# Deformable convolution block: samples contracted once per round over four batches instead of once per tile

## The chip, the cores and the metric

The kernel runs on one core of a Trainium2 chip (trn2). The metric is the device time of one execution in microseconds (us). The kernel before took 514.3 us, the median of three executions (513.63 to 515.12). TensorE is called PE, VectorE DVE, ScalarE ACT, GpSimd POOL and SyncE SP, as in the rows.

## The reference

The input `x` is (4, 32, 32, 32) in fp32: 4 batches, 32 channels, a map of 32 by 32. Four residual blocks follow each other, each on the normalised map (32 groups of one channel, so each channel of each batch has its own mean and variance):

```python
x = x + _L0_conv_ref(_gn(x), ...)   # deformable convolution, 8 groups of 4 channels
x = x + _L1_conv_ref(_gn(x), ...)   # deformable convolution with a mask
x = x + _L2_conv_ref(_gn(x), ...)   # plain 3x3 convolution
x = x + _L3_conv_ref(_gn(x), ...)   # deformable convolution
```

The change is in the first block, the front of which makes the offsets; its samples come from an enlarged second map `feat_s`:

```python
offset, mask = om[:, :144].reshape(B, 8, 9, 2, H, W), sigmoid(om[:, 144:]).reshape(B, 8, 9, H, W)
py = offset[:, :, :, 0] + ky + row          # 8 groups, 9 taps, every pixel
px = offset[:, :, :, 1] + kx + column
val = _bilinear(fg, py, px) * mask          # 4 channels of each group
out = einsum('bgtchw,goct->bgohw', val, dcn_w.reshape(8, 4, 4, 9)) + dcn_b
return relu(out) + feat_arm
```

## The kernel before, in words

**The samples of block 1.** The 4096 pixels (4 batches of 1024) are 32 tiles of 128 pixels, a tile being four rows of one batch; two tiles are a step, so there are 16 steps. Bilinear weights are hats, max(0, 1 - |distance|). For each step ACT and PE make the column hats of the *next* step (distances as matmuls with `SELB`, L1217; ACT takes them out of PSUM with an absolute value, L524, and makes the hats, L532), and POOL and ACT the row hats (L383, L538, L544, L393). For each tile PE then multiplies column hats with the map: six groups k = 0 to 5 (two halves of the channels times three rows of taps) of three fp32 matmuls of 160 columns, `products` (L1221 to L1234). The groups go through four PSUM banks (`Z_BANK`). DVE multiplies each bank by the row hats (L826, six per tile) and sums over the rows with two reduces (L838) into `VAL`; POOL adds halves for the second of them (L400).

**The contraction.** `VAL` of a tile, 128 pixels by 288 (8 groups, 9 taps, 4 channels), is transposed by PE in three chunks of 96 (`transposes`, L1236 to L1242), copied from PSUM to `VALT` by ACT (`values`, L547 to L551), and multiplied with `wt` (`contract`, L1244 to L1250: three fp32 matmuls, the samples as the stationary operand, 32 columns of weights moving). DVE adds the 128x32 result to `YACC` (`add_result`, L855 to L859). PE issues the transposes of the *previous* tile after the group k = 2 of a tile, and the contraction of the previous tile after k = 5, so a tile's samples pass PE, DVE, PE and ACT while the next tile is under way.

An fp32 matmul of the program stands in the trace as two matmuls and two weight loads; PE runs its instructions strictly in the order of the program.

**The order of the loops.** On PE and DVE the loop over batches is the outer one, four times over pairs of steps (L1260, L1261; L870, L871), so a body holds four tiles. ACT and POOL loop over pairs of steps (L572, L415). A flag `far` makes further passes when offsets are large; here there is one pass.

**The end of block 1.** After the last tile PE transposes and contracts it, then turns `YACC` (pixels on partitions) into the map's layout, batch and channel on partitions, by eight transposes (L1293 to L1299) and keeps itself busy with idle matmuls (`keep_warm`, L1170). ACT takes the relu with bias into `RES` in two halves of 512 columns (L655), DVE adds each half to `X` and takes its statistics (L960, L750), and `normalise` (L752) begins block 2: mean and variance (L754), the root on ACT (L505), and the shifted copies from which PE convolves the offsets of block 2 (`conv`, L1302 to L1316). That convolution is written as matmuls of 32 output columns in four column groups of one bank, a batch each.

**The front.** POOL zeroes buffers with memsets (L339, L356 to L361) beside DVE's small casts and the copy `UP4` (L906 to L911), which PE's `columns` (L1176) waits for.

```python
        VALT = sb("VALT", [CHUNK, NCHUNK * PT])
        YACC = sb("YACC", [P, TILES_B * (B + 1) * C])
def values(event):
    act.wait_ge(S0["t_ready"], SEED + event + 1)
    act.wait_ge(S0["w_ready"], SEED + event)
    nc.scalar.copy(VALT[:, :], T_BANK[0:CHUNK, 0:NCHUNK * PT]).then_inc(S0["vt_done"], 1)
def transposes(event, val0, vpar):
    pe.wait_ge(s["val_ready"], SEED + val0)      # both reduces of the previous tile
    pe.wait_ge(s["vt_done"], SEED + event)
```

Of the kernel before, what the change touches and what calls it, by code (L numbers as in the profile page):

```python
# [23 lines left out]
B, C, H, W = 4, 32, 32, 32  # L24
HW = H * W
P = B * C
# [3 lines left out]
K = 3  # L30
# [37 lines left out]
GROUPS = ((0, 1), (2, 3), (4, 5), (6, 7, 8))  # L68
NEEDS = [1 + [c in g for g in GROUPS].index(True) for c in ((k * K + K - 1) * SPX // 512 for k in range(HALVES * K))]

# [21 lines left out]
def build(nc, A, out):  # L92
# [7 lines left out]
    with ExitStack() as ctx:  # L100
# [25 lines left out]
        def later(offset, cols):  # L126
# [30 lines left out]
                 for n in range(2)]  # L157
# [18 lines left out]
        VALT = sb("VALT", [CHUNK, NCHUNK * PT])  # L176


        YACC = sb("YACC", [P, TILES_B * (B + 1) * C])
# [77 lines left out]
                  "half_sum", "val_ready", "t_ready", "vt_done", "w_ready", "y_done", "y_zero", "res_mm", "x_done", "x_added")  # L257
# [9 lines left out]

        xnb_zero, fc_zero, hat_zero = sem("xnb_zero"), sem("fc_zero"), sem("hat_zero")
# [57 lines left out]
        def _(pool):  # L326
# [30 lines left out]
            nc.gpsimd.memset(YACC[:, :], 0.0).then_inc(S0["y_zero"], 1)  # L357
# [3 lines left out]
            nc.gpsimd.memset(XR[:, :, 1:H + 1, 0:W:W - 1], 0.0).then_inc(border_zero, 1)  # L361

# [122 lines left out]
        def _(act):  # L485
# [61 lines left out]
            def values(event):  # L547

                act.wait_ge(S0["t_ready"], SEED + event + 1)
                act.wait_ge(S0["w_ready"], SEED + event)  # L550
                nc.scalar.copy(VALT[:, :], T_BANK[0:CHUNK, 0:NCHUNK * PT]).then_inc(S0["vt_done"], 1)  # L551

            def sample():
                act.wait_ge(S0["flag_ready"], 1)
                far = act.value_load(FLAGI[0:1, 0:1], min_val=0, max_val=1)
                with act.Fori(0, far * (NWIN - 1) + 1) as v:
                    fill0 = act.snap(v * (STEPS + 1))
                    done0 = act.snap(v * (TILES * 6))
                    event0 = act.snap(v * (TILES + 1))

# [11 lines left out]
                    with act.Fori(0, STEPS // 2) as i:  # L572
                        for u in range(2):
                            step = 2 * i + u
# [5 lines left out]
                            values(event0 + step * STEP)  # L580
# [6 lines left out]
                            values(event0 + step * STEP + 1)  # L587
# [61 lines left out]
            for q in (2, 3):  # L649
                transposed_offsets(q)  # L650
            sample()
            act.wait_ge(ld_w0, 128)
            for j in range(2):
                act.wait_ge(s["res_mm"], j + 1)
                nc.scalar.activation(RES[:, j * 512:(j + 1) * 512], D_BANK[j][:, :], ACT.Relu,  # L655
                                     bias=BIAS[:, 0:1]).then_inc(s["x_done"], 1)

            def row_layer(s, n, bias, modulated):
# [23 lines left out]
                shifted_copies(n, X)  # L682
# [58 lines left out]
        def _(dve):  # L741
# [63 lines left out]
            def sample():  # L805
# [49 lines left out]
                def add_result(event, e, tpar):  # L855
                    dve.wait_ge(s["w_ready"], SEED + event + 1)
                    y = YACC[:, bass.ds(e * C, C)]
                    nc.vector.tensor_tensor(y, W_BANK[:, tpar * C:(tpar + 1) * C], y,
                                            ALU.add).then_inc(s["y_done"], 1)  # L859
# [4 lines left out]
                with dve.Fori(0, far * (NWIN - 1) + 1) as v:  # L864
# [5 lines left out]
                    with dve.Fori(0, B) as b:  # L870
                        with dve.Fori(0, STEPS // (2 * B)) as i:  # L871
                            for u in range(2):
                                sub = 2 * i + u
                                step = dve.snap(b * (STEPS // B) + sub)
                                for t in range(STEP):
                                    tile = step * STEP + t
                                    dve.wait_ge(s["row_ready"], SEED + (fill0 + step) * STEP + t + 1)
                                    tile_step(u, t, n00 + tile * 6, event0 + tile, tile0 + tile)
# [4 lines left out]
                    add_result(event0 + TILES, B, 0)  # L883
# [61 lines left out]
            for b in range(B):  # L945
                t = REL[:, b * TILES_B * NREL:(b + 1) * TILES_B * NREL]
                ins = nc.vector.scalar_tensor_tensor(t, TOGEN0[:, :], FLAGP[:, :], t, ALU.mult, ALU.add)  # L947
                if b == 0:
                    ins.then_inc(s["rel_ready"], 1)
# [7 lines left out]
            for j in range(2):  # L957
                dve.wait_ge(s["x_done"], j + 1)
                half = slice(j * 512, (j + 1) * 512)
                nc.vector.tensor_tensor(X[:, half], X[:, half], RES[:, half], ALU.add).then_inc(s["x_added"], 1)  # L960
                dve.wait_ge(s["x_added"], j + 1)
                ins = statistics(j)
            link(ins)

            def row_layer(s, n, modulated, add_half):
# [38 lines left out]
                normalise(n)  # L1004
# [32 lines left out]
                dve.wait_ge(yr_zero, 1)  # L1037

# [130 lines left out]
        def _(pe):  # L1169
# [26 lines left out]
            def sample():  # L1196
# [5 lines left out]
                near = pe.snap(1 - far)  # L1202
                y_end = pe.snap(far * ((NWIN - 1) * (TILES + 1)) + (TILES + 1 + SEED))

# [16 lines left out]
                def products(parity, t, b, rows, n0, ks):  # L1221

                    hat = hat_fill(parity).rearrange("p (f x) -> p f x", f=FILLS)
                    for k in ks:
# [4 lines left out]
                        for kx in range(K):  # L1229
                            lhs = hat[:, half * TAPS + ky * K + kx, t * PT:(t + 1) * PT]  # L1230
                            rhs = FT0[:, bass.ds(b, 1), half, :, y].rearrange("p b c y -> p (b c) y")
# [12 lines left out]
                def contract(event, wpar):  # L1244
                    pe.wait_ge(s["vt_done"], SEED + event + 1)
                    pe.wait_ge(s["y_done"], SEED + event)
                    for q in range(NCHUNK):
                        ins = nc.tensor.matmul(W_BANK[:, wpar * C:(wpar + 1) * C], VALT[:, q * PT:(q + 1) * PT],  # L1248
                                               wt[:, q, :], start=(q == 0), stop=(q == NCHUNK - 1))
                    ins.then_inc(s["w_ready"], 1)  # L1250

                with pe.Fori(0, far * (NWIN - 1) + 1) as v:
# [7 lines left out]
                    with pe.Fori(0, B) as b:  # L1260
                        with pe.Fori(0, STEPS // (2 * B)) as i:  # L1261
                            for u in range(2):
                                sub = 2 * i + u
                                step = pe.snap(b * (STEPS // B) + sub)
                                nfill = pe.snap(fill0 + step + 1)
                                for t in range(STEP):
                                    tile = step * STEP + t

                                    rows = [nc.s_assert_within(
                                        pe.snap(near * (4 * STEP * sub + 4 * t + ky) + general), 0, ROWS - WIN,  # L1270
                                        skip_runtime_bounds_check_because="one of the two terms is zero")
                                        for ky in range(K)]
                                    n0 = pe.snap(n00 + tile * 6)
# [264 lines left out]
```

## Time and profile before

| | us | |
|---|---|---|
| median of three executions | 514.3 | 513.63 to 515.12 |
| the profiled execution | 514.86 | its span, from first to last instruction, is 513.1 |
| front, before the first sample product | 0 to 53 | |
| samples of block 1 (32 tiles) | 53 to 279 | |
| end of block 1 | 279 to 292 | |
| blocks 2 to 4 | 292 to 513 | |

The table is read from the left: the stretch that the change rewrites is 53 to 292 us of the span, and one memset of the front is moved and one added. Busy time in the page counts an instruction from its start to its end; matmuls overlap each other, so PE can be busy all the time and still be waiting for another engine in between. For that reason the starts of single instructions are read below, not only shares.

### The profile page before, as it was taken

What the parts mean: (1) busy time and instruction counts of PE and PEld (TensorE: products, weight loads), DVE (VectorE), ACT (ScalarE), POOL (GpSimd) and SP (SyncE); (2) the same over time, 40 slices, a digit from 0 to 9 for tenths busy, and PEclk for the clock granted to TensorE, in tenths of its full rate; (3) what the DMA queues carried; (4) which work ended last, traced back from release to release, by engine and by line L of the source; (5) the groups of instructions that cost most, each with busy time, mean ns of one, the idle gap of its engine ahead of it and who ended that gap; (6) DMA issues with size and microseconds to landing.
All of it is one profiled execution on the core that took longest, in us unless ns stands there. A gap on an engine that the chain in (4) does not pass through costs nothing.

```text
span 513.1 us, 11688 instructions
## 1 busy us (share of the span) xinstructions
PE 467.1 (91%) x3441; PEld 408.8 (80%) x3441; DVE 433.9 (85%) x719; ACT 411.2 (80%) x549; POOL 278.0 (54%) x191
## 2 busy tenths in 40 slices
PE   1897899999999999999999898999995599999994
PEld 0694799999999999999997346999991236899993
DVE  4898579988988998989897874898999887589897
ACT  5486899999999999999999797877765188787771
POOL 6244566666666566665667200588880000278884
PEclk9899899999999999999999999999997889999998
DMA  5500000000000000000000000000000000000001
GB/s 141 122 6 1 1 2 2 0 0 0 0 0 0 0 0 0 0 0 0 0 0 0 0 1 0 2 0 0 0 1 1 0 2 1 1 0 0 1 0 42
DMA packets 3504, 4.17 MB, mean 8 GB/s; under 512 B 1769, under 2 KB 2732, under 8 KB 3482
## 3 DMA queue, kind: packets, MB, share of 16 engines
q1 hardware_dynamic: 2956, 3.41, 2.5%
q10 hardware_dynamic: 528, 0.52, 0.3%
q8 instruction: 9, 0.15, 0.1%
q14 instruction: 11, 0.09, 0.1%
HBM read 2.36 MB, written 0.52 MB: 6 GB/s over the span
## 4 chain that ended last, share of the span: by engine, by line
PE 78%; DVE 11%; ACT 5%; issue 4%; POOL 1%; DMA 1%; DVEq 0%; ACTq 0%; POOLq 0%
PE PB L1233 30%; PE PB L1347 24%; PE PB L1217 6%; PE PB L1329 4%; PE PB L1248 4%; PE PB L1240 3%; DVE XR L773 3%; PE PB L1313 2%; PE PB L1173 2%; PE PB L1412 1%; PE PB L1184 1%; ACT HAT L671 1%; DVE BST L750 1%; DVE HAT L906 1%; DMA X<-in_x 1%
## 5 line engine op out<-in xcount | busy, mean ns | idle before, releaser
L1233 PE MATMUL PB<-ARENA,HAT 128*128 x1152 | 181.5, 300 | 0.3 <-issue 0.3
L1233 PEld LDWEIGHTS PB<-ARENA,HAT 128*128 128x128 f32 x1152 | 161.4, 190 | 3.1 <-issue 0.9
L826 DVE TENSOR_TENSOR PROD<-PB,ROWH 128x480 f32<-128x480 f32 x192 | 117.9, 653 | 22.6 <-PE PB L1233 19.5
L1347 PEld LDWEIGHTS PB<-ARENA,HAT 128*128 128x128 f32 x1152 | 128.8, 192 | 3.3 <-issue 3.3
L1347 PE MATMUL PB<-ARENA,HAT 128*128 x1152 | 129.1, 275 | 2.4 <-ACT ARENA L678 2.4
L671 ACT ACTIVATE HAT<-ROWH,PCONST 32x1152 f32<-32x1152 f32 x72 | 90.2, 1253 | 11.0 <-PE PB L1347 10.1
L524 ACT ACTIVATE HAT<-PB 128x512 f32<-128x512 f32 x153 | 85.5, 597 | 12.0 <-PE PB L1217 11.4
L400 POOL TENSOR_TENSOR PROD<-PROD 128x720 f32<-128x720 f32 x32 | 53.8, 1681 | 59.4 <-DVE PROD L826 59.4
L532 ACT ACTIVATE HAT<-HAT,PCONST 128x1024 f32<-128x1024 f32 x66 | 82.9, 1256 | 0.5
L838 DVE TENSOR_REDUCE VAL<-PROD 128x144 f32<-128x1440 f32 x64 | 78.8, 1273 | 4.8 <-DVE PROD L826 1.5
L1217 PE MATMUL PB<-ARENA,SELB 110*128 (+1 forms) x306 | 59.0, 274 | 3.7 <-ACT HAT L524 2.7
L393 POOL TENSOR_TENSOR ROWH<-ROWD,RELMSK 128x1440 f32<-128x1440 f32 (+1 forms) x18 | 45.9, 2550 | 25.2 <-ACT ROWD L544 24.4
L1042 DVE TENSOR_TENSOR PROD<-PB,ARENA 128x480 f32<-128x480 f32 x64 | 37.7, 603 | 18.9 <-PE PB L1347 18.3
L451 POOL TENSOR_TENSOR PROD<-PROD 128x576 f32<-128x576 f32 x16 | 22.8, 1423 | 53.5 <-DVE PROD L1042 53.5
L383 POOL TENSOR_TENSOR ROWD<-RELMSK,PCONST 128x1440 f32<-128x1440 f32 (+1 forms) x18 | 47.6, 2645 | 4.9 <-DVE RELMSK L947 4.7
L1173 PE MATMUL PB<-IDENT 128*128 128x512 f32 (+2 forms) x70 | 35.0, 629 | 11.6 <-DVE MV L754 11.6
L1217 PEld LDWEIGHTS PB<-ARENA,SELB 110*128 110x128 bf16 x306 | 29.7, 107 | 9.3 <-issue 3.1
L1329 PE MATMUL PB<-WR,RELMSK 128*128 128x288 f32 x128 | 33.8, 415 | 2.6 <-DVE ARENA L971 1.7
L434 POOL TENSOR_TENSOR ARENA<-ARENA,PCONST 128x36 f32<-128x36 f32 x22 | 6.5, 296 | 54.1 <-DVE ARENA L1008 33.4
L1173 PEld LDWEIGHTS PB<-IDENT 128*128 128x128 f32 x70 | 14.0, 222 | 27.2 <-issue 16.2
L1042 DVE TENSOR_TENSOR ROWH<-PB,ARENA 128x480 f32<-128x480 f32 x64 | 34.8, 597 | 0.0
L666 ACT ACTIVATE ROWH<-ROWD,PCONST 128x1152 f32<-128x1152 f32 x18 | 22.6, 1255 | 13.5 <-DVE ROWD L978 12.1
(156 smaller groups left out, 616.6 us busy)
## 6 DMA issues: line engine op xcount, KB each, us to landing
X<-in_x SPq DMA_DIRECT2D x1, 512.0 KB, 3.9
ARENA<-PROD SPq DMA_DIRECT2D x4, 128.0 KB, 2.8
out<-RES SPq DMA_DIRECT2D x1, 512.0 KB, 2.6
ROWD<-in_selb SPq DMA_DIRECT2D x1, 495.0 KB
TOGEN<-in_togen SPq DMA_DIRECT2D x1, 288.0 KB
WR<-in_wr SPq DMA_DIRECT2D x2, 144.0 KB, 2.4
ARENA<-RES ACTq DMA_DIRECT2D x2, 128.0 KB, 3.1
ARENA<-RES SPq DMA_DIRECT2D x2, 128.0 KB, 3.6
```

The lines of the kernel that those rows point to most:

```text
L400: nc.gpsimd.tensor_tensor(prod[:, :, 0:w // 2], prod[:, :, 0:w // 2], prod[:, :, w // 2:w], ALU.add).then_inc(s["half_sum"], 1)
L524: nc.scalar.activation(hat[:, c:c + m], D_BANK[(parity * len(CHUNKS) + k) % 2][:, 0:m], ACT.Abs).then_inc(S0["abs_done"], 1)
L532: nc.scalar.activation(hat[:, c:e], hat[:, c:e], ACT.Relu, bias=PONE, scale=-1.0).then_inc(S0["hat_done"], 1)
L671: return nc.scalar.activation(HATR[part, parity, :, :, part].rearrange("p r t m -> p (r t) m"), DXA[part, :].rearrange("p (m x) -> p m x", ...
L826: ins = nc.vector.tensor_tensor(prod.rearrange("p (m r w) -> p m r w", m=nb, w=w), z.rearrange("p (m r w) -> p m r w", m=nb, w=w), rowh.un ...
L838: nc.vector.tensor_reduce(VAL[:, t, half * VC // 2:(half + 1) * VC // 2], PROD[:, half, 0:K * BANK_COLS].rearrange("p (m w) -> p m w", w=w ...
L1042: nc.vector.tensor_tensor(PRODR[q][:, (j * TAPS + a) * R_COLS:(j * TAPS + e) * R_COLS].rearrange("p (m c) -> p m c", c=C), Z_BANK[j * 2 + ...
L1173: nc.tensor.matmul(bank[:, 0:4 * n].rearrange("p (r m) -> p r m", r=4), IDENT[:, :], IDENT[:, 0:n].unsqueeze(1).to_broadcast([P, 4, n]), s ...
L1217: ins = nc.tensor.matmul(bank[:, o:o + SPX], SELB[:, f % TAPS, :], XPARTS[:, f // TAPS, bass.ds(px0, SPX)], start=True, stop=True)
L1233: ins = nc.tensor.matmul(o, lhs, rhs, start=True, stop=True)
L1329: nc.tensor.matmul(Z_BANK[y % 4][:, 0:R_TERMS], XNB[:, y, :], weights[:, :], start=True, stop=True).then_inc(s["fc_mm"], 1)
L1347: ins = nc.tensor.matmul(Z_BANK[j * 2 + k][:, (t - a) * R_COLS:(t - a + 1) * R_COLS].rearrange("p (y o) -> p y o", y=R_WIN), HATR[:, parit ...
```

## The change

The batch becomes the inner loop. A round is eight tiles: four batches, two tiles (256 pixels) each; there are four rounds. The offsets, masks and row positions are stored in this order, so the tile `STEP*j + t` of the position matmuls becomes tile `j % B * TILES_B + j // B * STEP + t`.

`VALT` now holds the transposed samples of a whole round (96 partitions by 4 batches, 3 chunks, 256 pixels; 3072 columns where there were 384). `contract` runs once per round, in the first tile of the next round, with the operands swapped: the weights are stationary (32 columns), 256 pixels move, and the four batches are four column groups of one bank, so its result has the map's layout. It is twelve fp32 matmuls. It runs four times in the loop, the first time on the zeroes of `VALT`, and once at the end. `add_result` adds 128x256 once per round. The eight transposes of `YACC` and the `keep_warm` behind them are gone. Relu, addition and statistics of the first three rounds (768 columns) are done before the last tile's contraction is back (the first half's statistics only); the last 256 columns follow it. The sum goes into `RES`, ACT copies it back to `X` in block 2. POOL zeroes `VALT` as well, and `YACC` after the other buffers.

```diff
+ROUNDS = STEPS // B
+RCOLS = STEP * PT
+EARLY = (ROUNDS - 1) * RCOLS
-        VALT = sb("VALT", [CHUNK, NCHUNK * PT])
-        YACC = sb("YACC", [P, TILES_B * (B + 1) * C])
+        VALT = sb("VALT", [CHUNK, B, NCHUNK, RCOLS])
+        YACC = sb("YACC", [P, (ROUNDS + 1) * RCOLS])
...
-            nc.gpsimd.memset(YACC[:, :], 0.0).then_inc(S0["y_zero"], 1)
             pool.wait_ge(scaled_ready, 1)
             nc.gpsimd.memset(YR[:, :], 0.0).then_inc(yr_zero, 1)
             nc.gpsimd.memset(XR[:, :, 0:H + 2:H + 1, :], 0.0).then_inc(border_zero, 1)
             nc.gpsimd.memset(XR[:, :, 1:H + 1, 0:W:W - 1], 0.0).then_inc(border_zero, 1)
+            nc.gpsimd.memset(VALT[:, :, :, :], 0.0)
+            nc.gpsimd.memset(YACC[:, :], 0.0).then_inc(S0["y_zero"], 1)
...
-            def values(event):
+            def values(event, b, t):
                 act.wait_ge(S0["t_ready"], SEED + event + 1)
-                act.wait_ge(S0["w_ready"], SEED + event)
-                nc.scalar.copy(VALT[:, :], T_BANK[0:CHUNK, 0:NCHUNK * PT]).then_inc(S0["vt_done"], 1)
+                nc.scalar.copy(VALT[:, b, :, t * PT:(t + 1) * PT],
+                               T_BANK[0:CHUNK, 0:NCHUNK * PT].rearrange("p (q m) -> p q m", q=NCHUNK)
+                               ).then_inc(S0["vt_done"], 1)
...
+                    act.wait_ge(S0["y_done"], round0 + (SEED + ROUNDS))
+                    nc.scalar.activation(RES[:, 0:EARLY], YACC[:, RCOLS:RCOLS + EARLY], ACT.Relu,
+                                         bias=BIAS[:, 0:1]).then_inc(S0["half_made"], 1)
                     for k in range(3):
                         part = HAT[:, FILL_COLS + k * third:FILL_COLS + (k + 1) * third]
                         nc.scalar.activation(part, part, ACT.Copy, scale=0.0).then_inc(half_zero, 1)
-                        if k == 1:
-                            values(event0 + TILES)
+                        if k == 0:
+                            values(event0 + TILES, B - 1, 1)
...
+                if n == 1:
+                    nc.scalar.copy(X[:, :], RES[:, :]).then_inc(x_kept, 1)
...
-                                    add_result(event0 + tile, (sub * STEP + t) * (B + 1) + b, t)
+                                if b == 0 and t == 1:
+                                    add_result(round0 + i, i)
+                    dve.wait_ge(s["half_made"], v + 1)
+                    nc.vector.tensor_tensor(RES[:, 0:EARLY], RES[:, 0:EARLY], X[:, 0:EARLY], ALU.add).then_inc(s["half_added"], 1)
+                    dve.wait_ge(s["half_added"], v + 1)
+                    statistics(0, RES)
...
-                def contract(event, wpar):
+                def contract(event, turn):
                     pe.wait_ge(s["vt_done"], SEED + event + 1)
-                    pe.wait_ge(s["y_done"], SEED + event)
+                    pe.wait_ge(s["y_done"], SEED + turn)
                     for q in range(NCHUNK):
-                        ins = nc.tensor.matmul(W_BANK[:, wpar * C:(wpar + 1) * C], VALT[:, q * PT:(q + 1) * PT],
-                                               wt[:, q, :], start=(q == 0), stop=(q == NCHUNK - 1))
+                        for b in range(B):
+                            ins = nc.tensor.matmul(W_BANK[b * C:(b + 1) * C, 0:RCOLS], wt[:, q, :], VALT[:, b, q, :],
+                                                   start=(q == 0), stop=(q == NCHUNK - 1))
                     ins.then_inc(s["w_ready"], 1)
...
-                                    contract(event, t)
+                                if b == 0 and t == 0:
+                                    contract(event, round0 + i)
```

On PE, at the end of the first tile of a step, `PB7` is the bank of the contraction, `PB0` and `PB1` take distances and `PB2` to `PB5` products. Before, in every tile:

```order
L1233 MATMUL PB2<-ARENA,HAT 128x160 x3
L1226 REGISTER_ALU
L1233 ISA
L1233 MATMUL PB3<-ARENA,HAT 128x160 x3
L1245 REGISTER_ALU
L1248 MATMUL PB7<-WT,VALT 128x32 x3
```

Now, in the first tile of a round:

```order
L1248 MATMUL PB2<-ARENA,HAT 128x160 x3
L1241 REGISTER_ALU
L1248 ISA
L1248 MATMUL PB3<-ARENA,HAT 128x160 x3
L1260 REGISTER_ALU
L1261 ISA
L1264 MATMUL PB7<-VALT,WT0 32x256 x12
```

In the other seven tiles of a round the distances follow the last products directly; the place among the products is the same as before.

On POOL, the front's memsets, between the enlarging of the map and the offsets' third parts. Before:

```order
L354 TENSOR_TENSOR ROWH<-PROD 128x32x15
L356 MEMSET ARENA 110x2x256
L357 MEMSET YACC 128x1280
L359 MEMSET YR 128x1024
L360 MEMSET XR 96x4x2x32
L361 MEMSET XR 96x4x32x2
L367 TENSOR_TENSOR HAT<-ROWH,HAT 128x4x36 x16
```

Now:

```order
L359 TENSOR_TENSOR ROWH<-PROD 128x32x15
L361 MEMSET ARENA 110x2x256
L363 MEMSET YR 128x1024
L364 MEMSET XR 96x4x2x32
L365 MEMSET XR 96x4x32x2
L366 MEMSET VALT 96x3072
L367 MEMSET YACC 128x1280
L373 TENSOR_TENSOR HAT<-ROWH,HAT 128x4x36 x16
```

`YACC` moved behind the three memsets of `YR` and `XR`, and the memset of `VALT` stands new before it, in one unbroken row of memsets.

On ACT, from the last step to the root of block 2. Now, with the copy of the last tile one place earlier and the relu of the last 256 columns last:

```order
L603 ACTIVATE RES<-YACC,BIAS 128x768
L605 REGISTER_ALU
L609 ACTIVATE HAT<-HAT 128x1536
L555 ISA
L556 COPY VALT<-PB 96x3x128
L609 ACTIVATE HAT<-HAT 128x1536 x2
L563 ISA
L563 COMPARE_AND_BRANCH
L668 ACTIVATE RES<-YACC,BIAS 128x256
L511 ACT_TABLE_LOAD
L511 ACTIVATE STD<-MV,PCONST 128x1
```

Before, two of the three passes over `HAT` stood ahead of the copy and one behind it, and the two relus of 512 columns after that; two passes now stand between the copy and the last relu.

## Rows read from the trace of the kernel before

**Rows 1.** The page, part 1: busy us, share of the span, instructions.

```profile
PE 467.1 (91%) x3441; PEld 408.8 (80%) x3441; DVE 433.9 (85%) x719; ACT 411.2 (80%) x549; POOL 278.0 (54%) x191
```

**Rows 2.** Busy time by stretch: eight tiles; us, then each engine's busy us (instructions).

```profile
122.84:177.97 55.13, 55.13 (x434) 52.87 (x433) 49.77 (x73) 51.21 (x69) 34.71 (x16) 1.00 0.00 0
```

**Rows 3.** Timeline, PE, one tile: start us, length us, engine, line, operation.

```profile
127.94 0.53 PE L1240 MATMUL PB<-IDENT,VAL 128*96 128x128 f32 x3
...
129.57 1.79 PE L1233 MATMUL PB<-ARENA,HAT 128*128 x12
131.20 0.75 PE L1248 MATMUL PB<-WT,VALT 96*128 96x32 f32 x6
131.79 0.38 PE L1217 MATMUL PB<-ARENA,SELB 110*128 x2
...
134.90 0.49 PE L1240 MATMUL PB<-IDENT,VAL 128*96 128x128 f32 x3
```

**Rows 4.** Timeline, DVE, the same tile.

```profile
125.34 2.46 DVE L838 TENSOR_REDUCE VAL<-PROD 128x144 f32<-128x1440 f32 x2
...
131.40 0.66 DVE L826 TENSOR_TENSOR PROD<-PB,ROWH 128x480 f32<-128x480 f32 x1 [0.16 <-PE PB L1233]
132.19 2.46 DVE L838 TENSOR_REDUCE VAL<-PROD 128x144 f32<-128x1440 f32 x2
```

**Rows 5.** Timeline, PE, the convolution in four column groups and what follows it.

```profile
291.73 2.78 PE L1313 MATMUL PB<-XR,CONVW 96*32 96x512 f32 x24 [0.60 <-DVE XR L773]
294.44 1.99 PE L1173 MATMUL PB<-IDENT 128*128 128x512 f32 x4
```

**Rows 6.** Timeline, POOL, in the front.

```profile
2.85 4.37 POOL L339 MEMSET ARENA<- 128x5120 f32 x1 [2.41 <-issue]
...
11.39 1.09 POOL L354 TENSOR_TENSOR ROWH<-PROD 128x480 f32<-128x480 f32 x1
...
12.88 1.17 POOL L357 MEMSET YACC<- 128x1280 f32 x1
...
15.13 0.53 POOL L361 MEMSET XR<- 96x256 f32 x1
```

**Rows 7.** Timeline, DVE, in the front.

```profile
11.57 4.18 DVE L906 CAST HAT<-PCONST 128x128 bf16<-128x128 f32 x1
12.49 3.32 DVE L908 CAST IDENTB<-IDENT 128x128 bf16<-128x128 f32 x1
...
16.39 2.28 DVE L911 COPY HAT<-ROWH 128x4096 f32<-128x4096 f32 x1
```

**Rows 8.** The chain that ended last, in order of time, the piece before PE's `columns`.

```profile
16.47 2.21 DVE HAT L911
```

**Rows 9.** Timeline, ACT and DVE, the end of block 1 and block 2's offsets.

```profile
280.25 0.47 ACT L551 COPY VALT<-PB 96x384 f32<-96x384 f32 x1 [0.54 <-PE PB L1240]
280.63 1.48 ACT L595 ACTIVATE HAT<-HAT 128x1536 f32<-128x1536 f32 x1
...
281.67 0.19 DVE L858 TENSOR_TENSOR YACC<-PB,YACC 128x32 f32<-128x32 f32 x1 [1.48 <-PE PB L1248]
...
283.46 0.69 DVE L960 TENSOR_TENSOR X<-X,RES 128x512 f32<-128x512 f32 x1 [1.60 <-ACT RES L655]
...
284.19 0.69 DVE L750 BATCH_NORM_STATS2 BST<-X 128x6 f32<-128x512 f32 x1
...
286.24 0.21 DVE L754 BATCH_NORM_AGGREGATE MV<-BST 128x2 f32<-128x12 f32 x1
...
294.58 0.69 ACT L662 ACTIVATE PROD<-PB,BIAS 128x512 f32<-128x512 f32 x1 [0.79 <-PE PB L1313]
```

**Rows 10.** Timeline, PE, idle matmuls before the convolutions of blocks 2 and 3.

```profile
286.59 4.53 PE L1173 MATMUL PB<-IDENT 128*128 128x512 f32 x10 [1.00 <-DVE MV L754]
...
389.74 4.83 PE L1173 MATMUL PB<-IDENT 128*128 128x512 f32 x6 [5.71 <-DVE MV L754]
```

**Rows 11.** Busy time during the second of these; the granted clock is the number after POOL's.

```profile
389.80:393.70 3.90, 3.90 (x5) 1.79 (x6) 3.54 (x8) 3.44 (x5) 0.00 (x0) 0.50 0.00 0
```

More of the change, by code:

```diff
@@ L650, in _ @@
                 transposed_offsets(q)
+            act.wait_ge(ld_w0, 128)
             sample()
[L652 to L656, printed above, removed]
+            act.wait_ge(s["y_zero"], 2)
+            nc.scalar.activation(RES[:, EARLY:HW], YACC[:, RCOLS + EARLY:], ACT.Relu, bias=BIAS[:, 0:1]).then_inc(s["x_done"], 1)
             def row_layer(s, n, bias, modulated):
@@ L955, in _ @@
             sample()
[L957 to L963, printed above, removed]
+            nc.vector.memset(TMASK[:, :], 0.0).then_inc(s["y_zero"], 1)
+            dve.wait_ge(s["x_done"], 1)
+            nc.vector.tensor_tensor(RES[:, EARLY:HW], X[:, EARLY:HW], RES[:, EARLY:HW], ALU.add).then_inc(s["x_added"], 1)
+            dve.wait_ge(s["x_added"], 1)
+            link(statistics(1, RES))
             def row_layer(s, n, modulated, add_half):
@@ L1259, in sample @@
                     distances(0, fill0, 0, range(nchunk), True)
[L1260 to L1273, printed above, removed]
-                                    event = pe.snap(event0 + tile)
-                                    for k in range(HALVES * K):
-                                        if PLAN[t][k] is not None:
-                                            distances(1 - u, nfill, (step + 1) * SPX, (PLAN[t][k],))
-                                        if t == 0:
-                                            pe.wait_ge(s["hat_done"], SEED + (nfill - 1) * len(GROUPS) + NEEDS[k])
-                                        products(u, t, b, rows, n0, (k,))
-                                        if k == K - 1:
-                                            transposes(event, val00 + tile * 2, 1 - t)
-                                    contract(event, t)
@@ new lines, in sample @@
+                    round0 = pe.snap(v * (ROUNDS + 1))
+                    with pe.Fori(0, ROUNDS) as i:
+                        round_row = pe.snap(near * (4 * STEP * i) + general)
+                        for b in range(B):
+                            u = b % 2
+                            step = pe.snap(i * B + b)
+                            nfill = pe.snap(fill0 + step + 1)
+                            for t in range(STEP):
+                                tile = step * STEP + t
+                                rows = [nc.s_assert_within(
+                                    pe.snap(round_row + near * (4 * t + ky)), 0, ROWS - WIN,
+                                    skip_runtime_bounds_check_because="one of the two terms is zero")
+                                    for ky in range(K)]
+                                n0 = pe.snap(n00 + tile * 6)
+                                event = pe.snap(event0 + tile)
+                                for k in range(HALVES * K):
+                                    if PLAN[t][k] is not None:
+                                        distances(1 - u, nfill, (step + 1) * SPX, (PLAN[t][k],))
+                                    if t == 0:
+                                        pe.wait_ge(s["hat_done"], (nfill - 1) * len(GROUPS) + (SEED + NEEDS[k]))
+                                    products(u, t, b, rows, n0, (k,))
+                                    if k == K - 1:
+                                        transposes(event, val00 + tile * 2, 1 - t)
+                                if b == 0 and t == 0:
+                                    contract(event, round0 + i)
@@ L1288, in sample @@
                     keep_warm(1, D_BANK[0], 64)
[L1289 to L1300 removed]
+                    contract(event0 + TILES, round0 + ROUNDS)
             def conv(n, done):
```

77 lines of the change are left out of this document (36 added, 41 removed).

## The prediction

> **What bounds the kernel now.** The page comes first: PE is busy for 91% of the span, DVE for 85%, ACT for 80% [rows 1]. That does not say who waits for whom, so the stretch of the change is read by itself, as busy time by stretch: eight tiles of block 1 take 55.13 us, 6.89 a tile, with PE busy all of it, weight loads 52.87, ACT 51.21 and DVE 49.77 [rows 2]. The reader is to see there that three engines are within a tenth of the limit, and that PE looks like the bound.
>
> The starts of single instructions say otherwise. DVE's two reduces of one tile begin at 125.34 and last 2.46 us, so they end at 127.80 [rows 4]. PE begins the transposes of that tile at 127.94 [rows 3], 0.14 us later: that is about the time a signal needs between the two, and PE had been held for it. PE then issues three more product groups, the last twelve matmuls from 129.57, and its contraction at 131.20 [rows 3]. DVE needs the last of these products: its sixth multiplication starts at 131.40, the reduces of this tile at 132.19, and they end at 134.65 [rows 4]. So reduce, transposes, three product groups, multiplication and reduce form **a ring** of 134.65 - 127.80 = 6.85 us, and a tile takes 6.89. PE is busy and paced by this ring at the same time. In the next tile the transposes could have begun at 134.65 + 0.14 = 134.79 and began at 134.90 [rows 3]: there PE was late, by 0.11 us.
>
> Nothing that the change takes out of PE lies in the ring. The contraction stands after the third group (131.20), on the way to the next transposes, where PE waits for DVE anyway.
>
> **The loop, what goes.** A contraction holds PE for 131.79 - 131.20 = 0.59 us [rows 3]. Without it PE would be at the transposes at 134.31 and wait 0.48 us for 134.79. Of 0.59 us a tile, only PE's lateness comes back, on average 6.89 - 6.85 = 0.04 us: 31 tiles give **-1.3 us**. DVE's small additions after the reduces lie beside PE's groups and cost the ring nothing, nor does taking them out help it. ACT's copies stay, 32 and one.
>
> **The loop, what comes.** Four contractions of twelve fp32 matmuls, 24 records each. The nearest row is block 2's convolution: also 24 records of 32 output columns in four column groups, from 291.73 until the next matmul at 294.44, that is 2.71 us for 512 moving columns [rows 5]. For 256 columns it is half, 1.36, if the columns count, and 2.71 if loading and issuing do. I take 1.4, since 24 records of 512 columns in 2.71 us already show the four groups at work side by side. Less is excluded; a round's contraction is real work in PE's order. It stands where the old one stood, in front of transposes for which PE has 0.48 us to spare: 0.92 us late, four times, **+3.7 us** (bounds 3.5 and 8.9). The ring has no slack to win it back. Queued behind it on PE are the distances of the next fill, for which ACT waits; ACT's 51.21 of 55.13 us [rows 2] leaves it room. Loop together: +2.4.
>
> **The front.** POOL's memset of 5120 columns takes 4.37 us and that of 1280 takes 1.17 [rows 6], 0.83 ns a column; 3072 columns come to 2.66, and 2.6 once the overlap with its neighbours is taken off. `YACC` only moves. What waits: DVE's cast of 128 columns runs from 11.57 to 15.75 and the next, just as small, from 12.49 to 15.81 [rows 7]. They start while POOL adds (11.39 to 12.48) and end right after its unbroken row of memsets, at 15.66 [rows 6]. The copy of 4096 columns follows at 16.39, and it is in the chain that ended last [rows 8]; PE's `columns` and all of block 1 come after it. With the added memset in the same row, POOL ends, and DVE starts its copy, 2.6 us later: **+2.6 us**. Bounds: -3.2, if the casts slip in between two memsets and the second one's 12.49 to 15.81 [rows 7] shrinks to some 0.1, and +2.6.
>
> The Trainium skill, "SBUF — State Buffer", section "Who interferes with whom", says that VectorE and GpSimd share a port pair and that the second instruction to issue blocks until the first one finishes. Read to the letter, the cast would have waited for POOL's addition alone and ended near 12.5; the rows show it held until the last memset. By that reading a longer row of memsets costs nothing, and this term is 0.
>
> **The end of block 1.** Eight transposes, two relus of 512 columns and their idle matmuls go; before, the last addition at 281.67 was followed by the mean and variance at 286.24 [rows 9]. Now: the last contraction is 0.8 us longer, so the addition is at 282.5 and, with 256 columns between 0.19 (32) and 0.69 (512), done by 282.9. ACT is not free then. Its copy of the last tile is at 280.25, a pass over `HAT` takes 1.48 from 280.63 [rows 9], and two now follow the copy: until 283.5. Then relu of 256 columns (0.4, by the copy of 384 columns in 0.47), addition 0.4, statistics 0.69 [rows 9]: mean and variance at 285.1, **-1.1 us** (bounds -1.7, if ACT were free, and 0). The early relu, addition and statistics of the other 768 columns lie beside it: ACT waited 0.54 us before that copy and has a pass of 1.48 less ahead of it, and DVE waited 1.48 us before its addition, 2.3 with the longer contraction [rows 9], for 1.7 of work. If that cover failed, DVE's addition would be later by the remainder, some tenths.
>
> **PE's clock.** With transposes and idle matmuls gone PE has nothing between some 282.2 and 285.1, where it waited 1.00 [rows 10]. Ahead of block 3's convolution it waited 5.71 us and then took 4.83 us for six idle matmuls, where ten took 4.53 [rows 10], at a granted clock of 0.50 [rows 11], the lower of the two levels (1.2 GHz). If that happened here, ten would take up to 8.05, less the 0.60 us that PE waits for the shifted copies [rows 5]: up to +2.9, or nothing. The idle time is half as long as there, I take **+0.6**.
>
> The copy of `RES` to `X` on ACT, some 1.0 us between 0.47 for 384 columns and 1.48 for 1536, comes before an instruction for which ACT waited 0.79 us [rows 9]; I cost it at nothing, and at 0.3 us if nothing else covers it. The regrouped positions and matmuls are as many and as long as before.
>
> **Sum.** 514.86 us of the profiled execution + 2.6 + 2.4 - 1.1 + 0.6 = 519.4. That execution lies 0.56 above the median, so the forecast for a median is **518.8 us**, slower by 0.9%.
>
> **Rivals.** (1) *PE is the bound after all.* Then 32 contractions of 0.59 leave and four of 1.4 come: -18.9 + 5.6 = -13.3 in the loop, and 514.86 + 2.6 - 13.3 - 1.1 + 0.6 - 0.56 = 503.1. It decides if the transposes do not wait for the reduces. For it: PE is busy in all of the 55.13 us [rows 2]. Against it: transposes 0.14 us behind the end of the reduces [rows 3, 4]. The Trainium skill, "Perfetto Trace Analysis", section "Identifying the Most-Contended Engine", judges the tensor engine by the share of its weight loads and says to optimize the most contended engine first; 52.87 of 55.13 us points at PE, so by that rule this rival is what happens. (2) *The casts do not wait for the longer row*, front 0: 516.2. The rows speak against it, the skill's rule for it. (3) *The casts slip in*: a wait of POOL (L358) now stands directly behind the first memset, and a gap there would let DVE in: front -3.2, 513.0. Against it: the casts got nothing done between 12.49 and POOL's end at 15.66 [rows 6, 7]. (4) *The column groups run one after another*: 24 matmuls of half of 2.71/6 = 0.45, 5.4 us, late by 4.9 four times: +19.6 instead of +3.7, 534.7. Rows 5 speak against it.
>
> **How the numbers follow.** Forecast 0.70, PE the bound 0.09, front unmoved 0.10, casts early 0.07, groups in turn 0.04. What a measurement can tell from no change is 0.3%, 1.5 us, so 512.8 to 515.8 counts as the same. Slower: 0.68 of the forecast, 0.06 of the unmoved front and the 0.04, 0.78. Same: 0.02, 0.04 and 0.05 of the early casts, 0.11. Faster: 0.09 and 0.02. The forecast's own range is 517.0 to 521.5 (the clock from 0 to +2.9, the contraction somewhat above half); for 8 in 10 it reaches down to the early casts, 513.0, and leaves out (1) and (4).
>
> **What would show it.** Right: transposes 0.14 us behind the reduces in every tile but the first of a round, tiles of 6.85 us there and one of 7.8 per round; the 24 records of a contraction in about 1.4 us; DVE's two casts ending with POOL's last memset near 18.3 and the copy starting near 19; mean and variance 1.1 us closer to the last reduce. Wrong: tiles near 6.3 us, a contraction over 2.5 us, or a copy of 4096 columns that starts at 16.4 or before.

## The result, and where the time went

The changed kernel takes **518.4 us** in the median of 20 executions (514.27 to 521.23), the kernel before 513.8 in as many beside it (513.6 to 515.34): a ratio of 1.0056, with a 95% interval of 1.0037 to 1.0076. It is slower, and its median is near the forecast (518.8). The executions fall into groups: seven of the 20 lie at 514.27 to 514.56, one at 516.07 and twelve at 517.74 to 521.23. The median is one of the upper group, and 1.0090 times that of the kernel before; the means (517.3 and 514.2) differ by 3.1 us only. A second set of the unchanged file (run 1) gave 519.19 (514.46 to 520.53) against 514.17, 1.0113 (1.0098 to 1.0128). The two intervals do not meet, so neither tells how far another set of executions may lie. Something in the changed kernel comes out differently from one execution to the next, and the traces show where.

Page of the changed kernel, busy time (its execution took 520.59 us, span 518.7; it is the second longest of the 20, with a mean granted clock of 0.966 where those from 518.29 to 519.05 us have 0.969 to 0.973, and none of those has a profile):

```profile
PE 457.8 (88%) x3349; PEld 391.8 (76%) x3349; DVE 433.6 (84%) x692; ACT 412.2 (79%) x550; POOL 283.2 (55%) x192
```

PE has 9.3 us less to do than before [rows 1] and the span is 5.65 longer. Cut at four instructions, the two traces compare so (us; "sixth product" is the start of DVE's sixth multiplication of the first tile):

| stretch | before | after | change | forecast |
|---|---|---|---|---|
| start to the sixth product (front) | 60.75 | 63.86 | +3.1 | +2.6 |
| to the end of the last reduce (loop) | 218.72 | 220.67 | +1.95 | +2.4 |
| to the mean and variance (end of block 1) | 6.76 | 5.55 | -1.2 | -1.1 |
| to block 2's convolution (PE's clock) | 5.49 | 7.32 | +1.8 | +0.6 |
| to the end | 221.33 | 221.30 | 0 | 0 |

**The loop.** Two timelines of the changed kernel around the turn from the first round to the second, PE and then DVE:

```profile
117.16 0.53 PE L1255 MATMUL PB<-IDENT,VAL 128*96 128x128 f32 x3 [0.58 <-DVE VAL L852]
...
120.51 1.50 PE L1264 MATMUL PB<-VALT,WT 96*32 96x256 f32 x24
121.94 0.39 PE L1232 MATMUL PB<-ARENA,SELB 110*128 x2
...
125.06 0.49 PE L1255 MATMUL PB<-IDENT,VAL 128*96 128x128 f32 x3
...
131.88 0.53 PE L1255 MATMUL PB<-IDENT,VAL 128*96 128x128 f32 x3 [0.54 <-DVE VAL L852]
```

```profile
121.47 2.46 DVE L852 TENSOR_REDUCE VAL<-PROD 128x144 f32<-128x1440 f32 x2 [0.19 <-DVE PROD L840]
...
129.28 2.46 DVE L852 TENSOR_REDUCE VAL<-PROD 128x144 f32<-128x1440 f32 x2
```

The transposes at 131.88 start 0.14 us behind the reduces' end (129.28 + 2.46 = 131.74), and PE had been idle for 0.54: that is the ring, with PE to spare. At the turn the contraction holds PE for 121.94 - 120.51 = 1.43 us, the transposes come at 125.06, 1.13 behind the reduces' end at 123.93, and the tile takes 129.28 - 121.47 = 7.81 us. With the tiles counted from 0, the distances from one reduce's end to the next are 6.85 us from tile 2 on, except 6.95 for the first tile of a round and 7.81 for the second, which comes behind the contraction.

**The front.** DVE and then POOL in the changed kernel's profile:

```profile
11.56 2.35 DVE L923 CAST HAT<-PCONST 128x128 bf16<-128x128 f32 x1
12.48 1.49 DVE L925 CAST IDENTB<-IDENT 128x128 bf16<-128x128 f32 x1
13.89 3.97 DVE L926 CAST SELB<-ROWD 110x1152 bf16<-110x1152 f32 x1
17.78 2.27 DVE L928 COPY HAT<-ROWH 128x4096 f32<-128x4096 f32 x1
```

```profile
12.41 0.52 POOL L361 MEMSET ARENA<- 110x512 bf16 x1
12.88 0.95 POOL L363 MEMSET YR<- 128x1024 f32 x1
...
14.55 2.70 POOL L366 MEMSET VALT<- 96x3072 f32 x1
17.20 3.96 POOL L367 MEMSET YACC<- 128x1280 f32 x1
```

The first two casts were not held to the end of the row, as they had been before [rows 6, 7]: they ended at 13.91 and 13.97, just behind the memset of `YR`. The third was held by the memset of `VALT`, until 17.25, and the copy then held the memset of `YACC` (3.96 us against 1.17 [rows 6]). The copy starts 1.4 us later than before, not 2.6. PE lost most of the rest. Its `columns` before, and in the changed kernel:

```profile
18.73 5.16 PE L1184 MATMUL PB<-IDENT,HAT 128*128 128x128 f32 x32 [2.44 <-DVE HAT L911]
```

```profile
20.11 6.48 PE L1201 MATMUL PB<-IDENT,HAT 128*128 128x128 f32 x32 [3.50 <-DVE HAT L928]
```

It had waited 3.50 us, the granted clock was 0.50 (1.2 GHz) from 19.0 to 25.5 (before: 18.5 to 21.5), and the 32 transposes took 6.48 us where 5.16 were enough before.

**The end of block 1.** PE in the changed kernel, then a row by stretch whose third number from the end is the granted clock:

```profile
285.83 1.50 PE L1264 MATMUL PB<-VALT,WT 96*32 96x256 f32 x24 [0.21 <-ACT VALT L556]
290.44 7.03 PE L1190 MATMUL PB<-IDENT 128*128 128x512 f32 x10 [3.10 <-DVE MV L768]
297.40 2.78 PE L1320 MATMUL PB<-XR,CONVW 96*32 96x512 f32 x24
```

```profile
289.00:295.00 6.00, 4.56 (x6) 2.01 (x7) 5.42 (x13) 5.34 (x7) 1.82 (x3) 0.50 0.01 1
```

The mean and variance come 1.2 us sooner after the last reduce. PE has waited 3.10 us by then, its clock is at the lower level, and the ten idle matmuls ahead of the convolution take 7.03 us where they took 4.53 [rows 10]. So the gain is spent.

### The profile page after: what moved, and what is told of

It is laid out like the page before. It is cut to its first block, busy times and chain, and to the rows that moved or that the text cites. A ratio compares the mean times of both kernels' runs of the same rounds, so it can differ in the third digit from the quotient of the medians.

```text
span 518.7 us, 11256 instructions
## 1 busy us (share of the span) xinstructions
PE 457.8 (88%) x3349; PEld 391.8 (76%) x3349; DVE 433.6 (84%) x692; ACT 412.2 (79%) x550; POOL 283.2 (55%) x192
## 4 chain that ended last, share of the span: by engine, by line
PE 62%; DVE 17%; issue 11%; ACT 5%; DVEq 2%; POOL 1%; DMA 1%; ACTq 0%; POOLq 0%
PE PB L1354 23%; PE PB L1248 17%; DVE VAL L852 5%; PE PB L1336 4%; PE PB L1190 4%; DVE PROD L840 4%; PE PB L1232 3%; PE PB L1320 3%; PE PB L1255 3%; PE PB L1419 1%; PE PB L1201 1%; PE PB L1264 1%; ACT HAT L683 1%; DVE XR L787 1%; DMA X<-in_x 1%
## 5 line engine op out<-in xcount | busy, mean ns | idle before, releaser
L1190 PE MATMUL PB<-IDENT 128*128 128x512 f32 (+2 forms) x64 | 34.9, 677 | 13.7 <-DVE MV L768 13.7
L544 ACT ACTIVATE ROWD<-ROWD 128x1440 f32<-128x1440 f32 (+1 forms) x18 | 24.1, 1340 | 13.5 <-POOL ROWD L389 13.3
```

Source lines behind the costliest of these rows:

```text
L1190: nc.tensor.matmul(bank[:, 0:4 * n].rearrange("p (r m) -> p r m", r=4), IDENT[:, :], IDENT[:, 0:n].unsqueeze(1).to_broadcast([P, 4, n]), s ...
```

## The experiments

**1. The same kernel again.** No edit.

> The changed kernel, unaltered, once more. Its executions spread from 514.3 to 521.2 us, those of the kernel before from 513.6 to 515.3. Front theory: the spread lies in when DVE's casts get in between POOL's memsets; in another profiled execution the copy of 4096 columns (17.78 to 20.05 in the first profile) starts elsewhere, at some 15.9 if all casts get in before the long memset (execution then near 514.5) or near 19 if they wait for the whole row. Clock theory: the copy starts at 17.78 again and what differs is the granted clock of PE: a stretch at 0.50 more or less, of 1 to 2 us each, in the front (19 to 26, 56 to 60) or at the end of block 1 (288.6 to 295.5). Loop theory: the steps of two tiles differ from 13.70 us. Time 514.3 to 521.2, median near 518.4.

519.19 us (514.46 to 520.53); the profiled execution was the one of 514.46. DVE there:

```profile
11.56 1.47 DVE L923 CAST HAT<-PCONST 128x128 bf16<-128x128 f32 x1
12.48 0.60 DVE L925 CAST IDENTB<-IDENT 128x128 bf16<-128x128 f32 x1
13.01 1.58 DVE L926 CAST SELB<-ROWD 110x1152 bf16<-110x1152 f32 x1
14.51 2.27 DVE L928 COPY HAT<-ROWH 128x4096 f32<-128x4096 f32 x1
```

The casts slipped in behind POOL's first memset, and this time POOL was held: its memset of the 96x256 borders took 3.11 us instead of 0.45. `columns` ran from 16.89 in 3.97 us at the higher clock, and the sixth product came at 58.20, 5.66 us sooner than in the first profile. The loop was the same (201.85 us from tile 2 to tile 31, against 201.82). So the spread is mostly in the front, and the clock theory holds as a consequence of it: PE waited less and kept its clock there. Another 0.8 us is at the end of block 1, where the convolution began 6.51 us behind the mean and variance instead of 7.32.

**2. The kernel before with the longer row.** A scratch buffer is zeroed where `VALT` is:

```diff
+PADV = sb("PADV", [CHUNK, B * NCHUNK * STEP * PT])
...
-nc.gpsimd.memset(YACC[:, :], 0.0).then_inc(S0["y_zero"], 1)
 nc.gpsimd.memset(YR[:, :], 0.0).then_inc(yr_zero, 1)
...
+nc.gpsimd.memset(PADV[:, :], 0.0)
+nc.gpsimd.memset(YACC[:, :], 0.0).then_inc(S0["y_zero"], 1)
```

> The kernel before, with the front's row of memsets as in the changed kernel (a scratch buffer of 96 partitions by 3072 columns after the borders, then YACC), nothing else. If the longer row costs what the front of the changed profile showed (copy 1.4 us later, PE's columns another 1.3 at the lower clock, positions 2.7 later), the time is 2 to 3 us above the kernel before (516 to 517), and its executions spread over some us as those of the changed kernel do. If the longer row is hidden (the casts do not wait for it), 514, no spread. If the casts come in early, 511.

517.79 us (512.56 to 518.2), 1.0072 (1.0059 to 1.0085), with the spread. The profiled execution, the one of 512.56, has its copy at 14.51. The longer row alone makes the spread and 3.6 us of loss, where 2 to 3 were expected: five of the six executions lie between 517.34 and 518.2. The changed kernel lost 5.0 in the same set (run 1).

**3. Both memsets behind the evacuation of the columns**, where POOL waits.

```diff
+pool.wait_ge(S0["ft_dve"], H // 4)
 nc.gpsimd.memset(VALT[:, :, :, :], 0.0)
```

> The changed kernel with both memsets (VALT and YACC) moved behind the evacuation of the map, where POOL waits from 21 to 36 us. Front theory: POOL's row then ends at 14.5 and is shorter than before, DVE's copy starts at 15.5 or earlier, positions at 23 instead of 26.6; the time falls by 3 to 4 us against the changed kernel, to 514.5 to 515.5, and the spread between executions disappears. Rival (the loop alone makes the loss, the front is hidden later): time stays at 518.

A miss: 527.66 us (525.06 to 531.56). The copy was early, at 14.76. But POOL, which seemed idle, was wanted at 23: the memsets ran from 22.89 to 26.65, POOL's first subtraction of the offsets' parts came behind them, DVE waited for it, and PE for DVE. PE there, two stretches of that run and one of the changed kernel:

```profile
21.10 4.62 PE L1420 MATMUL PB<-OM,ARENA 66*128 66x216 f32 x24
27.74 2.44 PE L1420 MATMUL PB<-OM,ARENA 66*128 66x216 f32 x8 [2.02 <-DVE RELMSK L946]
...
31.68 6.08 PE L1420 MATMUL PB<-OM,ARENA 66*128 66x216 f32 x16
```

```profile
26.00:28.50 2.50, 0.76 (x4) 0.76 (x5) 1.30 (x5) 0.99 (x6) 1.95 (x5) 1.00 0.01 3
29.00:48.50 19.50, 19.50 (x86) 17.32 (x85) 12.69 (x43) 9.88 (x35) 5.38 (x12) 0.50 0.01 1
```

```profile
29.00:40.00 11.00, 11.00 (x83) 10.85 (x82) 10.75 (x37) 9.14 (x38) 5.23 (x12) 1.00 0.01 3
```

After those 2.02 us of waiting the clock was at 0.50 for the next 19.5 us, with PE busy in all of them; 16 matmuls took 6.08 us, where the higher clock does 32 in 6.08 (in run 9). All the matmuls of the positions ran from 21.10 to 45.33, 24.2 us, against 13.7 in the first profile (26.43 to 40.17): a wait of two us and the lower clock behind it cost about ten.

**4. Six idle matmuls behind the last contraction** (twelve records).

```diff
 contract(event0 + TILES, round0 + ROUNDS)
+keep_warm(6, T_BANK)
```

> The changed kernel with six idle matmuls put back on PE behind the last contraction, where it waits 3.1 us for the mean and variance. Clock theory: PE keeps the higher clock, the ten idle matmuls ahead of block 2's convolution take 4.5 us instead of 7.0, the convolution starts 5.5 us after the mean and variance instead of 7.3, and the time falls by 1.8 us to 516.6. Rival (the clock falls whatever PE does there, or the 7.3 us are the shifted copies): 518.4, and the convolution still 7.3 us behind.

520.75 us, no gain, for two reasons. The clock did stay up. But PE had twelve and ten records to run, the last until 297.88, so the convolution still began 6.82 us behind the mean and variance. And in this profile the front was the one that I had forecast, the first two casts held to the end of POOL's row at 18.22 and the third behind them:

```profile
11.56 6.75 DVE L923 CAST HAT<-PCONST 128x128 bf16<-128x128 f32 x1
12.48 5.88 DVE L925 CAST IDENTB<-IDENT 128x128 bf16<-128x128 f32 x1
18.29 0.74 DVE L926 CAST SELB<-ROWD 110x1152 bf16<-110x1152 f32 x1
18.95 2.28 DVE L928 COPY HAT<-ROWH 128x4096 f32<-128x4096 f32 x1
```

**5 and 6. A third of each contraction**, in the kernel before and in the changed one; two thirds of the products of samples and weights are left out.

```diff
-for q in range(NCHUNK):
+for q in range(1):
...
```

> The kernel before with a third of each contraction (one matmul of three, two records instead of six; two thirds of the products of samples and weights are left out). Ring theory: PE's time does not count, only its lateness goes; tiles 6.85 instead of 6.89, transposes 0.14 us behind the reduces, sixth multiplication of the first tile to the last reduce 217.4 instead of 218.7, time 1 to 1.5 us below the kernel before. Rival (PE is the bound): 0.4 us a tile, 32 times, 12.6 us less: 501.5.

> The changed kernel with a third of each contraction (8 records instead of 24; two thirds of the products of samples and weights are left out). Ring theory: a contraction takes 0.5 us, as much as PE has to spare, so the four late tiles of 7.81 become 6.85 to 6.9; sixth multiplication of the first tile to the last reduce falls from 220.7 to 217.0; the end of block 1 another 1.0 us earlier. Rival (the rounds' long tile comes from something else than the contraction's length, such as the wait for the copies or a code fetch at the loop's turn): tile stays at 7.8, 220.7.

Before: 512.82 us (0.9964, 0.995 to 0.9978). From tile 2's last reduce to tile 31's 199.36 us instead of 199.99; not the 12 us that PE as the bound would give. Of the 1.9 us between the two profiled executions another 0.7 lies ahead of that stretch and 0.6 behind it. Changed: the times are mixed with the front's (510.96 to 518.45), so the trace decides. PE at the same turn as above:

```profile
121.12 0.64 PE L1264 MATMUL PB<-VALT,WT 96*32 96x256 f32 x8
121.69 0.39 PE L1232 MATMUL PB<-ARENA,SELB 110*128 x2
```

The contraction takes 0.57 instead of 1.43, the tiles behind it 6.95 instead of 7.81, tile 2 to tile 31 199.25 instead of 201.82. What the contractions lost, 0.86 us three times, comes back whole; PE had no more slack to hide it in than the 0.48 forecast. The mean and variance did not come 1.0 us sooner, as expected here: they follow the last reduce by the same 5.55.

**7 and 8. PE's transposes one product group later**, in the kernel before and in the changed one.

```diff
-if k == K - 1:
+if k == K:
     transposes(event, val00 + tile * 2, 1 - t)
```

> The kernel before with PE's transposes of the previous tile one product group later (behind the fourth of six instead of the third). The ring then holds two product groups instead of three, 5.8 us; PE, with its own contraction in every tile, has 6.8 us of work. Ring and PE theory together: tiles 6.8, a gain of 0 to 3 us. Rival (the ring is not what paces the tiles; or PE then waits at the reduces with all four banks full): no change, or slower by some tenths a tile.

> The changed kernel with the same move, transposes behind the fourth product group. Here PE has 12.5 us of work in a step of two tiles, ACT 12.7, DVE 12.3, and the ring at 13.7 sets the step. Ring theory: the ring falls to 11.6, the step goes to what ACT and PE need with their signals, 12.8 to 13.2; 15 steps give 8 to 14 us: 505 to 511. Rival (PE is the bound after all): no gain, 518.

Before: 512.54 us (0.9965, 0.9952 to 0.9977), tile 2 to 31 198.38 us. Its transposes now start 1.1 to 1.3 us behind the reduces, and PE is busy in 40.95 of 41 us (129 to 170): PE is the bound, with a contraction in every tile. Changed: 511.11 us (506.75 to 513.07; 0.9899, 0.9844 to 0.9954), tile 2 to 31 **194.38 us instead of 201.82**, 7.4 less where 8 to 14 were expected. Most tiles take 6.3 to 6.5 us, and every fourth 7.7 to 7.8. What engines waited for there, in eight tiles (122 to 176 us); engine, line, what it waited for, then us in all, times, longest:

```profile
DVE PROD L840 <- PE PB L1248: 2.6, 7, 0.7
ACT ROWD L544 <- POOL ROWD L389: 2.1, 2, 1.1
PEld PB L1232 <- ACT HAT L530: 1.7, 4, 0.7
```

The ring is gone from the list. PE waits for ACT's hats, and ACT for POOL's row distances. So taking contractions out of PE was worth something, but only once the transposes left room for it.

**9. POOL waits for DVE's copy** before its row.

```diff
+pool.wait_ge(up4_ready, 1)
 nc.gpsimd.memset(YR[:, :], 0.0).then_inc(yr_zero, 1)
```

> The changed kernel with one wait more on POOL: its row of memsets behind the first short one starts only when DVE's copy of 4096 columns is done. Front theory (DVE's casts are held by whichever memsets are issued ahead of them, and PE's wait for the copy brings the lower clock): all casts done by 14, the copy from 14 to 16.3 in every execution, PE's columns at the higher clock, times together within 1 us near 514.0, as the best executions of the changed kernel (514.3). Rival (the memsets then run beside DVE's evacuations of the columns and hold those): positions as late as in the changed kernel, 517 to 519.

514.28 us (513.8 to 515.72, 12 executions): 0.9995 of the kernel before (0.9981 to 1.001), and the spread is gone. DVE in that run:

```profile
11.57 1.47 DVE L924 CAST HAT<-PCONST 128x128 bf16<-128x128 f32 x1
12.50 0.60 DVE L926 CAST IDENTB<-IDENT 128x128 bf16<-128x128 f32 x1
13.02 0.74 DVE L927 CAST SELB<-ROWD 110x1152 bf16<-110x1152 f32 x1
13.68 2.28 DVE L929 COPY HAT<-ROWH 128x4096 f32<-128x4096 f32 x1
```

**10. The same, and three idle matmuls** behind the last contraction (`keep_warm(3, T_BANK)`).

> The same with three idle matmuls (six records, 2.6 us) behind the last contraction, half of what the run with six put there; those six with the ten that follow ended only at 297.9 and held the convolution themselves. Clock theory: the clock stays at the higher level, PE is done with the ten in 4.5 us, the convolution starts 5.5 us after the mean and variance, 1.0 to 1.8 us below the run without them: 512.3 to 513. Rival (the clock falls anyway or the shifted copies hold the convolution): 514.

513.22 us (512.38 to 514.2; 0.9973, 0.996 to 0.9985). PE at the end of block 1:

```profile
282.44 2.84 PE L1191 MATMUL PB<-IDENT 128*128 128x512 f32 x6
285.61 4.53 PE L1191 MATMUL PB<-IDENT 128*128 128x512 f32 x10 [0.32 <-DVE MV L769]
290.73 2.78 PE L1322 MATMUL PB<-XR,CONVW 96*32 96x512 f32 x24 [0.60 <-DVE XR L788]
```

The ten take 4.53 us and the convolution begins 5.48 behind the mean and variance, as before the change; without them it was 6.51 in run 9.

**11 and 12. All three parts in the changed kernel; POOL's wait and the later transposes in the kernel before.**

> All three together in the changed kernel: POOL's wait, three idle matmuls, transposes behind the fourth product group. The parts are in different stretches and should add: front as in the run with POOL's wait, tile 2 to tile 31 in 194.4 us instead of 201.8, convolution 5.5 us after the mean and variance: 504.5 to 506, below both kernels, with executions within 1 us. Rival (PE, ACT and POOL near their limits give the later transposes back once the front or the clock differs): 509 to 511.

> The kernel before with POOL's wait and the later transposes. If the change's move of the contractions out of the tiles is what makes the later transposes pay, this one gains only what each part gives there: 2 us in the front (copy at 14 instead of 16.4) and 1.7 in the tiles (the later transposes alone gave 1.74): 510 to 511, some 5 us above the changed kernel with the same parts. Rival (the later transposes and the front would have done as much without the change): 505.

The changed kernel with all three: **505.06 us** (504.86 to 505.54), 0.9818 of the kernel before (0.9797 to 0.9839), faster than both. Tile 2 to 31 194.38, convolution 5.51 behind the mean and variance. The kernel before with its two: 510.54 (510.09 to 511.16; 0.9921, 0.9902 to 0.9941), tile 2 to 31 198.41. The change itself is thus worth 5.5 us where the ring does not set the tiles, 4.0 of them in those 29 tiles.

## Why the prediction came out as it did, and where it did not

- **What bounds the loop: shown.** Transposes 0.14 us behind the reduces, tiles of 6.85 us, 7.81 after a turn, were all forecast, and runs 5 to 8 tell the ring from PE as the bound: in the 29 tiles from 2 to 31 a third of the contraction gave the kernel before 0.6 us and a shorter ring 1.6, until PE bound it; a shorter ring gave the changed kernel 7.4. Rival 1 is out: weight loads fell from 408.8 to 391.8 us of busy time [rows 1], and the time rose. The rule of the Trainium skill ("Perfetto Trace Analysis", "Identifying the Most-Contended Engine"), by which the engine with the highest share is optimized first, was thus no guide to what this change gains by itself.
- **The loop's sizes.** What goes, -1.3, was a little too much. The changed kernel with short contractions needs 199.25 us for tile 2 to 31, the kernel before 199.99: -0.7, and tile 1 took 8.27 against 8.57, -0.3. I had taken PE's mean lateness for all 31 tiles, but part of it, 0.10 us, stays at the first tile of a round. What comes, +3.7, measured 0.86 three times and 0.42 at tile 1, behind the contraction on the zeroes (8.69 us in the first profile, 8.27 in run 6), +3.0. A contraction took 1.43 us where I had 1.4, so rival 4 is out. Together +1.95 instead of +2.4.
- **The front: the step that failed.** "With the added memset in the same row, POOL ends, and DVE starts its copy, 2.6 us later" holds in some executions only. Of the five profiles with the changed kernel's row (runs 1, 4, 6 and 8 and the first), the copy starts at 18.95 and 18.89 in two (+2.6 and +2.5), at 17.78 and 17.79 in two (+1.4), and at 14.51 in one (-1.9): my forecast, something between, and rival 3, each by turns. Run 2, the same row in the kernel before, has 14.51 too. By the sign that I had named for being wrong, a copy at 16.4 or before, the forecast of the front fails in runs 1 and 2. In the three profiles with the row of before (before, runs 5 and 7) it starts at 16.39 or 16.40. The first profile's +3.1 came near my +2.6 only because a smaller delay of the copy was joined by a loss that I had not counted, 1.3 us of `columns` at the lower clock. In run 4, where the copy came as forecast, the sixth product came 3.8 us later. The executions at 514.3, counted in the range through rival 3, are real.
- What decides who gets in is not shown. With the row of before it came out alike each time; in the new row the memset of `YR` (L363), which waits for a semaphore, stands second. In run 1 the first cast ended at 13.03, just behind the first memset (12.94), so DVE got in where that wait now stands; in the first profile it got in one memset later. No run put the old order's unbroken start ahead of the longer row.
- The Trainium skill, "SBUF — State Buffer", "Who interferes with whom", says that when DVE is in a 2-port mode, which casts and copies can take, whoever issues first has the ports shared with GpSimd for the whole instruction, and the other is blocked meanwhile. The rows agree for one instruction at a time (the third cast of the first profile, 3.97 us, held by one memset), and not as an order of turns: the first cast of run 4 was held for 6.75 us, through six memsets that all started after it. Rival 2, that reading to the letter, would have had the casts done near 12.5; no profile shows that (the earliest ends at 13.02, in run 2).
- **The end of block 1:** -1.2 against -1.1, with both of ACT's passes behind the last copy and the early work hidden, as forecast. Run 6 bears it out: a third of the last contraction left the 5.55 as it was, so ACT's passes set it there. The copy of `RES` to `X` (1.05 us, from 297.66) delays nothing, the time from the convolution to the end being the same.
- **PE's clock at the end of block 1** was mis-sized: +0.6 taken from a range of 0 to 2.9, +1.8 measured in the first profile, +1.0 in runs 1 and 9, +2.1, +1.7 and +2.4 in runs 3, 6 and 8. Run 10 shows the cause, since six idle records take it all back.

The total was within 0.4 us by luck in part: the front could have given anything from -2.6 to +3.8 at the sixth product (runs 1 and 4), the median of two groups of executions fell into the upper one, and the terms' errors have opposite signs. How the terms add up in an execution near the median is not shown, as none was profiled.

## What to carry to other kernels

Before taking work off the busiest engine, follow one unit of work round the engines and see what each step waits for: here 32 contractions less, with four long ones in their place, made the loop 1.95 us longer, and once one line had moved the transposes they were worth 4.0 us in 29 tiles (runs 11 and 12). A buffer that grows has its memset to pay too, and here it was paid in DVE's casts and copy, which were held beside POOL's memsets, so let POOL wait for the copy that matters (run 9). When PE loses work in a stretch where it waits, look at its granted clock in the next one.

## What the runs showed of the hardware that was not expected

- The same row of POOL's memsets let DVE's casts in at three different places, which shifted a copy by 4.4 us (14.51 to 18.95). Two executions of the same file with the copy at 14.51 and 17.78 took 514.46 and 520.59 us.
- PE's clock fell to 0.50 after a wait of about two us and stayed there for 19.5 us in which PE was busy all the time (run 3), whereas in the first profile, with 3.50 us of waiting, it was at 0.50 from 19.0 to 25.5 only.
